# A GNN kernel's head: the first pair's transposed state made by TensorE and PSUM copies instead of a DMA transpose

## What was changed

For the first pair the fp32 state h0 is transposed by four TensorE instructions into PSUM (p_first), in two halves; ScalarE writes the fp16 high part of hT from there and VectorE the low part, and the DMA transpose of this pair is gone. ScalarE makes the high part of hN in two halves, and so does GpSimd with the low part. The copy of the first layer's transposed weight moves from ScalarE to VectorE. The maximum of w_hh is broadcast by a matmul of its own after the first layer's weights, into another bank. TensorE makes the weights of layers 3 and 4 after it has waited for both parts of hT. VectorE takes the biases ahead of the second adjacency tile and the moments of pair 3 in step 0; ScalarE takes the high part of pair 2 after the first gate r. The third load of x is no longer behind the first DMA transpose on its queue. Left out of the diff are the declarations of semaphores and the renaming of two counts.

```diff
@@ -124,7 +124,9 @@
         p_v = [p_agg[1][:, 0:G3], p_z[:, 0:G3], p_y[:, 0:G3], p_s[:, 0:G3], p_in[:, 0:G3]]
...
         p_warm = p_s[:, 0:D]
-        p_max = p_agg[0][:, 0:G3]
+        p_first = p_agg[0]
+        p_max = p_s[:, 0:2 * D]
+        p_max_hh = p_r[:, 0:D]
         s_small_in = sem("small_in")
...
@@ -291,7 +303,7 @@
             def first_features(q):
                 wait(sp, s_h0lo, q + 1)
-                wait(sp, s_ht0, 16 * q)
+                wait(sp, s_ht0, 16 * (q - 1))
                 to_features(q).then_inc(s_ht0, 16)
...
@@ -329,7 +341,6 @@
             load_first_x(2)
...
             sp.dma_start(adj_in[1][:, :, :], adj_v[1]).then_inc(s_adj_in, 16)
-            first_features(0)
             load_first_x(3)
...
@@ -347,6 +358,12 @@
                 nc.tensor.matmul(p_v[l], wlT[:, l, :], ihT[:, :], start=True, stop=True).then_inc(s_pe_setup, 1)
+            def first_transposes(c0, c1):
+
+                for c in range(c0, c1):
+                    t = nc.tensor.transpose(p_first[:, c * 128:(c + 1) * 128], h0[0][:, c, :], ident[:, :])
+                return t
+
             def keep_clock(count):
...
@@ -363,6 +380,8 @@
                 keep_clock(4)
...
                 nc.tensor.transpose(p_in[:, 0:D], w_raw[:, 0, :], ident[:, :]).then_inc(s_pe_setup, 1)
+                pe.wait_ge(s_x0_half, 1)
+                first_transposes(0, 2)
                 for l in range(1, L):
...
@@ -373,15 +392,24 @@
                 pe.wait_ge(s_small_in, 48)
...
                 pe.wait_ge(s_max, 1)
-                for i in range(3):
+                for i in range(2):
                     t = nc.tensor.matmul(p_max[:, i * D:(i + 1) * D], w_max[:, i:i + 1].to_broadcast([128, 128]),
...
                 pe.wait_ge(s_ih_copied, 1)
+                pe.wait_ge(s_wl0_copied, 1)
+                layer_weights(0)
+                pe.wait_ge(s_x0, 1)
+                first_transposes(2, 4).then_inc(s_first_t, 1)
+                pe.wait_ge(s_max, 2)
+                nc.tensor.matmul(p_max_hh, w_max[:, 2:3].to_broadcast([128, 128]), ident_b[:, :],
+                                 start=True, stop=True).then_inc(s_pe_setup, 1)
                 pe.wait_ge(s_copied, 1)
-                layer_weights(0)
-                pe.wait_ge(s_copied, 2)
-                for l in range(1, L):
+                for l in (1, 2):
+                    layer_weights(l)
+                pe.wait_ge(s_first_hi, 1)
+                pe.wait_ge(s_first_lo, 1)
+                for l in (3, 4):
                     layer_weights(l)
...
@@ -436,7 +464,10 @@
                     if k < GP:
...
                             pe.wait_ge(s_hidden, 1)
-                        wait(pe, s_ht0, 16 * (pair + 1))
+                        if k == 0:
+                            pe.wait_ge(s_first_hi, 1)
+                            pe.wait_ge(s_first_lo, 1)
+                        wait(pe, s_ht0, 16 * pair)
                         wait(pe, s_r, k)
...
@@ -517,6 +548,8 @@
                 if chunks[0] == 0:
                     wait(act, s_shift, q + 1)
+                    if q == 2:
+                        act.wait_ge(s_first_t, 1)
                     wait(act, s_h0lo, before(q))
...
@@ -543,13 +576,20 @@
                 act.dma_start(rows[0:64, :], mask_v).then_inc(s_small_in, 16)
...
                 act.dma_start(rows[67:70, :], b_hh.rearrange("(g f) -> g f", g=3)).then_inc(s_small_in, 16)
-                first_state(0, 0, range(0, 4))
-                first_hi(0, 0)
-                act.wait_ge(s_pe_setup, WL0)
-                nc.scalar.activation(wlT[:, 0, :], p_in[:, 0:D], ACT.Copy).then_inc(s_copied, 1)
+                wait(act, s_shift, 1)
+                for c in range(2):
+                    t = relu(0, 0, c)
+                t.then_inc(s_x0_half, 1)
+                act.wait_ge(s_x0_half, 1)
+                nc.scalar.activation(hN[:, 0, 0, 0:2, :], h0[0][:, 0:2, :], ACT.Copy).then_inc(s_h0hi_half, 1)
+                first_state(0, 0, range(2, 4))
+                wait(act, s_x0, 1)
+                nc.scalar.activation(hN[:, 0, 0, 2:4, :], h0[0][:, 2:4, :], ACT.Copy).then_inc(s_h0hi, 1)
                 act.wait_ge(s_pe_setup, WL)
...
                                      ).then_inc(s_copied, 1)
+                act.wait_ge(s_first_t, 1)
+                nc.scalar.activation(hT[:, 0, 0, :], p_first[:, :], ACT.Copy).then_inc(s_first_hi, 1)
                 first_state(1, 1, range(0, 4))
...
@@ -599,9 +639,9 @@
             def first_steps():
                 first_state(2, 0, range(0, 4))
-                first_hi(2, 0)
                 act.wait_ge(s_bias, 1)
                 gate_r(0)
+                first_hi(2, 0)
                 gate_z(0)
...
@@ -685,26 +725,28 @@
             def weight_scales():
                 dve.wait_ge(s_pe_setup, MAX)
-                chained(nc.vector.tensor_reduce(top[:, 0:3], p_max.rearrange("p (i c) -> p i c", i=3),
+                chained(nc.vector.tensor_reduce(top[:, 0:2], p_max.rearrange("p (i c) -> p i c", i=2),
                                                 AX.X, ALU.max))
...
                 chunk_statistics(2, 0, 0)
+                dve.wait_ge(s_pe_setup, MAX_HH)
+                mark(nc.vector.tensor_reduce(top[:, 2:3], p_max_hh, AX.X, ALU.max))
+                chunk_statistics(2, 0, 1)
                 settle()
                 mark(nc.vector.tensor_scalar(top[:, 3:4], top[:, 0:1], top[:, 2:3], 2.0 ** 100, ALU.max, ALU.min))
-                chunk_statistics(2, 0, 1)
+                dve.wait_ge(s_first_hi, 1)
+                nc.vector.tensor_tensor(hT[:, 0, 1, :], p_first[:, :], hT[:, 0, 0, :], ALU.subtract
+                                        ).then_inc(s_first_lo, 1)
                 settle()
-                mark(nc.vector.tensor_scalar(top[:, 3:4].bitcast(I32), top[:, 3:4].bitcast(I32), 0x7F800000,
-                                             None, ALU.bitwise_and))
-                chunk_statistics(2, 0, 2)
-                settle()
+                chained(nc.vector.tensor_scalar(top[:, 3:4].bitcast(I32), top[:, 3:4].bitcast(I32), 0x7F800000,
+                                                None, ALU.bitwise_and))
                 chained(nc.vector.reciprocal(top[:, 5:6], top[:, 3:4]))
...
                                         ).then_inc(s_scales, 1)
-                chunk_statistics(2, 0, 3).then_inc(s_stats_own, 1)
                 dve.wait_ge(s_scales, 2)
...
@@ -719,7 +761,7 @@
             def biases():
-                dve.wait_ge(s_pe_setup, V_0 + 2)
+                dve.wait_ge(s_pe_setup, v_done(2))
                 chained(nc.vector.tensor_copy(bias[:, :], p_rows[:, 64:70]))
...
@@ -747,15 +789,20 @@
                     moments_of(q, q)
...
                 nc.vector.tensor_reduce(w_max[:, 0:1], ih_raw, AX.XY, ALU.max, apply_absolute_value=True)
+                dve.wait_ge(s_pe_setup, IH)
+                nc.vector.tensor_copy(ihT, p_r[:, 0:G3]).then_inc(s_ih_copied, 1)
                 dve.wait_ge(s_w_in[2], 16)
-                nc.vector.tensor_reduce(w_max[:, 1:2], w_raw, AX.XY, ALU.max, apply_absolute_value=True)
+                nc.vector.tensor_reduce(w_max[:, 1:2], w_raw, AX.XY, ALU.max, apply_absolute_value=True
+                                        ).then_inc(s_max, 1)
+                dve.wait_ge(s_pe_setup, WL0)
+                nc.vector.tensor_copy(wlT[:, 0, :], p_in[:, 0:D]).then_inc(s_wl0_copied, 1)
                 dve.wait_ge(s_w_in[1], 16)
...
                                         ).then_inc(s_max, 1)
-                dve.wait_ge(s_pe_setup, IH)
-                nc.vector.tensor_copy(ihT, p_r[:, 0:G3]).then_inc(s_ih_copied, 1)
                 weight_scales()
                 adjacency_tile(0, 0)
+                chunk_statistics(2, 0, 2)
+                chunk_statistics(2, 0, 3).then_inc(s_stats_own, 1)
                 dve.wait_ge(s_whi, 1)
...
@@ -763,11 +810,10 @@
                 moments_of(2, 0)
...
                 aggregated_lo(-1)
+                biases()
                 adjacency_tile(1, 1)
-                biases()
                 dve.wait_ge(s_x_in[3], 16)
                 statistics(3, 1)
-                moments_of(3, 1)
             def result_parts(k):
@@ -907,6 +953,8 @@
                     wait(dve, s_r, k + 1)
...
                                                    ALU.add, ALU.mult).then_inc(s_t, 1)
+                if k == 0:
+                    moments_of(3, 1)
                 if 1 <= k < GP - 1:
...
@@ -934,7 +982,7 @@
             def first_sum(q):
-                wait(pool, s_ht0, 16 * (q + 1))
+                wait(pool, s_ht0, 16 * q)
                 nc.gpsimd.tensor_tensor(h[:, q, :], hT[:, q, 0, :], hT[:, q, 1, :], ALU.add).then_inc(s_h0, 1)
...
@@ -956,10 +1004,15 @@
                 scale_shift(0, 0)
                 scale_shift(1, 1)
-                first_lo(0, 0)
+                pool.wait_ge(s_h0hi_half, 1)
```

(19 more changed lines are left out.)

## The program it belongs to

```python
h = maximum(layernorm(x), 0)            # x: 32 graphs x 256 nodes x 128 features
A = (adj != 0)                          # 32 x 256 x 256
for l in range(5):
    m = einsum('bnd,de->bne', h, weight[l])
    agg = einsum('bij,bid->bjd', A, m)
    gi = agg @ w_ih.T + b_ih;  gh = h @ w_hh.T + b_hh      # each split in r, z, n
    r = sigmoid(i_r + h_r);  z = sigmoid(i_z + h_z);  n = tanh(i_n + r * h_n)
    h = (1 - z) * n + z * h
out = x + h * nodemask[..., None]
```

## The kernel as it stood

| | |
|---|---|
| time, median of 3 runs | 403.62 us (403.32 to 404.27) |
| the profiled execution's own time | 403.49 us |
| its span in the profile | 401.7 us |
| TensorE busy | 394.0 us (98%) |
| VectorE / ScalarE / GpSimd busy | 343.8 / 306.3 / 273.2 us |
| granted TensorE clock, mean of the span | 0.995 |
| TensorE busy in 0 to 6.4, 6.4 to 9.4, 9.4 to 12.9 us | 4.59, 2.66, 3.46 us |
| TensorE busy in 12.9 to 18, 18 to 22, 22 to 26 us | 5.10, 3.92, 3.88 us |
| TensorE busy in 26 to 390 us, 390 to 402 us | 364.0, 6.35 us |

### Profiler output for the unedited kernel

The page is one execution under the profiler, slowest core; times in us unless marked ns, Lnnn a source line. Parts: engine busy times, 40 slices in busy tenths (PEclk is TensorE's granted clock), DMA queues, the critical chain, the costliest instruction groups (busy, mean ns, idle before and its releaser), DMA issues.

```text
span 401.7 us, 6718 instructions
## 1 busy us (share of the span) xinstructions
PE 394.0 (98%) x2155; PEld 213.8 (53%) x2155; DVE 343.8 (86%) x638; ACT 306.3 (76%) x492; POOL 273.2 (68%) x246
## 2 busy tenths in 40 slices
PE   7999999999999999999999999999999999999994
PEld 7545555555555555555555555555555555555552
DVE  6998988888998888988998889888899778786876
ACT  4997879797877777878777787979787767777663
POOL 4697667667677577678768768776867745455645
PEclk9999999999999999999999999999999999999997
DMA  8665473736343748455453639372742543442243
GB/s 243 153 146 140 60 173 55 158 55 157 67 66 83 168 88 162 90 122 118 117 81 79 171 59 167 77 158 54 158 76 55 92 89 44 91 54 54 52 80 104
DMA packets 125155, 42.35 MB, mean 105 GB/s; under 512 B 99066, under 2 KB 125120, under 8 KB 125120
## 3 DMA queue, kind: packets, MB, share of 16 engines
q1 hardware_dynamic: 124496, 41.63, 51.1%
q10 hardware_dynamic: 620, 0.30, 0.3%
HBM read 13.34 MB, written 4.19 MB: 44 GB/s over the span
## 4 chain that ended last, share of the span: by engine, by line
PE 93%; DVE 3%; ACT 1%; DMA 1%; issue 1%; POOL 0%; DVEq 0%
PE p_agg L414 17%; PE p_r L431 8%; PE p_z L432 8%; PE p_z L433 8%; PE p_z L431 8%; PE p_r L433 8%; PE p_r L432 8%; PE p_in L433 4%; PE p_in L432 4%; PE p_in L431 4%; PE p_hn L431 4%; PE p_hn L433 4%; PE p_hn L432 4%; DMA xs<-in_x 1%; DVE stats L683 0%
## 5 line engine op out<-in xcount | busy, mean ns | idle before, releaser
L983 POOL TENSOR_TENSOR hT<-h,hT 128x512 f16<-128x512 f32 x77 | 89.6, 1164 | 108.4 <-ACT hT L597 108.4
L993 POOL TENSOR_TENSOR zh<-z,h 128x512 f32<-128x512 f32 (+1 forms) x81 | 112.2, 1385 | 4.4 <-ACT z L591 3.3
L414 PE MATMUL p_agg<-A,hN 128*128 128x256 f16 x640 | 82.9, 273 | 0.0
L537 ACT ACTIVATE agg<-p_agg 128x512 f16<-128x512 f32 x80 | 47.8, 597 | 38.0 <-PE p_agg L414 37.3
L414 PEld LDWEIGHTS p_agg<-A,hN 128*128 128x128 f16 x640 | 62.6, 98 | 24.4 <-issue 0.4
L861 DVE TENSOR_TENSOR ru<-ru,p_in 128x512 f32<-128x512 f32 (+1 forms) x81 | 55.0, 680 | 23.5 <-PE p_in L433 23.3
L591 ACT ACTIVATE z<-p_z,bias_rz,scales 128x512 f32<-128x512 f32 x79 | 61.5, 778 | 10.3 <-PE p_z L433 10.3
L584 ACT ACTIVATE ru<-p_r,bias_rz,scales 128x512 f32<-128x512 f32 x80 | 60.9, 762 | 1.8 <-PE p_r L433 1.8
L908 DVE SCALAR_TENSOR_TENSOR ru<-p_hn,bias_hn,ru 128x512 f32<-128x512 f32 x80 | 59.3, 742 | 0.7 <-ACT ru L584 0.5
L827 DVE TENSOR_TENSOR agg<-p_agg,agg 128x512 f16<-128x512 f32 x80 | 54.4, 680 | 0.9 <-ACT agg L537 0.9
L569 ACT ACTIVATE p_s<-ru,bias,scales 128x512 f32<-128x512 f32 (+1 forms) x49 | 37.9, 773 | 17.1 <-DVE ru L861 16.9
(11 more groups left out here) (137 smaller groups left out, 760.8 us busy)
## 6 DMA issues: line engine op xcount, KB each, us to landing
adj_in<-in_adj SPq DMA_DIRECT2D x16, 512.0 KB, 4.4
xs<-in_x SPq DMA_DIRECT2D x16, 256.0 KB, 4.7
out<-adj_in SPq DMA_DIRECT2D x14, 256.0 KB, 2.5
hN<-hT SPq DMA_TRANSPOSE x77, 3.1
h<-in_L_gnn_weight SPq DMA_DIRECT2D x1, 320.0 KB, 5.0
hT<-hN SPq DMA_TRANSPOSE x16, 3.0
out<-adj_in ACTq DMA_DIRECT2D x1, 256.0 KB, 2.4
out<-h SPq DMA_DIRECT2D x2, 128.0 KB, 2.3
```

Source lines behind the costliest of these rows:

```text
L414: t = nc.tensor.matmul(p_agg[w][:, b * N:(b + 1) * N], hN[:, pair, part, 2 * b + hf, :], A[:, pair, 2 * b + hf, :], start=(m == 0), stop=( ...
L983: nc.gpsimd.tensor_tensor(hT[:, pair, 1, :], h[:, pair, :], hT[:, pair, 0, :], ALU.subtract).then_inc(s_lo, 1)
L993: nc.gpsimd.tensor_tensor(zh[k % 2][:, cols], z[k % 2][:, cols], h[:, slot(k), cols], ALU.mult).then_inc(s_zh, 1)
```

## Measured

New time over old: 1.0026, so close to no change.

| | time, median | |
|---|---|---|
| before, timed beside it | 403.67 us | 403.32 to 404.35, 13 runs |
| changed kernel | 404.64 us | 404.45 to 405.96, 13 runs |
| ratio | 1.0026 | 95% interval 1.0019 to 1.0033 |

The changed kernel is 0.26% slower, about 1 us. Timed again later, it took 404.77 us beside 403.47, ratio 1.0031 (1.0019 to 1.0043). By the medians that is a loss of 0.97 and of 1.30 us; by the lowest times of each pair of kernels it is 1.13 (404.45 against 403.32) and 1.11 us (404.47 against 403.36).

What follows compares the result with a forecast made beforehand. TensorE works without a gap from 26 us to the tail, so only the first 26 us count; ScalarE's delay arrives there as about 0.9 us. 403.62 + 0.9 gives 404.5 us, between 403.0 and 405.4.

Steps and rivals of the forecast that it cites:

- That the DMA transpose frees nothing: Head, pair 0: the transpose lands at an estimated 13.6 us, its reader starts at 13.73; removal frees nothing or 0.1 us.
- The delay of ScalarE: ScalarE, head: relus of pair 1 start at 10.9 instead of 9.68 us, those of pair 2 0.6 to 1.3 us late.
- the four terms given for pair 1: ScalarE ahead of pair 1's relus: copy 0.59, halves some 0.15, wait some 0.5 us; a small copy of about 0.25 leaves.
- the two small terms: ScalarE ahead of pair 1's relus: some 0.15 us more for the halves, about 0.25 us less for a small copy.
- That no slack gives the delay back: Behind TensorE's last wait before the steady part, at 25.83 us: no slack seen to give back about 0.9 us.
- most of the delay: Share of ScalarE's delay that arrives at TensorE's last wait before the steady part: about 0.9 us.
- The way to the other side: Head: earlier biases free first gate r by 0.6 us, third x early, pair 1 less delayed; 403.0 us, no separate chance.
- the steady part begins 0.6 us earlier: End of the head, last step of the case for a faster kernel: TensorE's steady part starts 0.6 us sooner, giving 403.0 us.

## Afterwards

### Why the prediction was right, and what it missed

**Main cause.** The kernel became about 1 us slower (404.64 against 403.67 us) because ScalarE got work and a wait at 10 us, and the chain from there to the end of the head passes the delay on in full. ScalarE waits 0.57 us for TensorE's fp32 transposes, then takes 0.60 us for the fp16 copy out of PSUM, and starts the relus of pair 1 at 10.84 instead of 9.68 us. Those of pair 2 start at 16.19 instead of 15.03, and TensorE's last wait ahead of the steady part ends at 27.14 instead of 25.83 us. In the kernel before, with the DMA transpose left in place, two copies put ahead of the same relus, whose results nothing reads, cost 1.33 us: 404.80 us beside 403.47, and 404.77 for the changed kernel timed with them. So a delay of ScalarE alone is enough for a loss of this size. That the two times agree to 0.03 us is in part luck, as 0.41 us of the copies' loss arose on the way, in a shift of GpSimd that took 0.61 instead of 0.20 us. With the moments of pair 3 put back and the transposes left, 0.90 us of loss stayed; with the DMA transpose put back and the moments left late, 0.47.

**That the DMA transpose frees nothing: right.** The prediction said that it lands an estimated 13.6 us into the kernel, just ahead of a reader that starts at 13.73 us behind the aggregation. The reader then started 0.99 us after the first matmul of that aggregation (12.74); in the changed kernel it is 0.87 (13.18 to 14.05), so the DMA held it by an estimated 0.1 us. With the transpose on TensorE the same reader started later, at 14.05 us, since VectorE began the adjacency tile, which the aggregation reads, at 12.27 instead of 11.19. A latency of 3.2 us was removed, and hardly any of it was being waited for.

**The delay of ScalarE: right in place and size, with a sum that doesn't add up.** The relus of pair 1 were forecast at 10.9 us and came at 10.84; those of pair 2 were forecast 0.6 to 1.3 us late and came 1.16 us late. But the four terms given for pair 1, a copy of 0.59, halves of 0.15, a small copy less of 0.25 and a wait of 0.5 us, make 0.99, hence 10.67 and not 10.9. Measured from start to start, the wait was 0.67 (0.57 of it idle) and the copy 0.49 us, and the two small terms cancelled: the work ahead of them, ScalarE's copy of the other layers' weights, started at 9.20 us in both kernels.

**The way of the delay: through GpSimd.** ScalarE's high part of pair 1 starts at 12.84 instead of 11.68 us, so GpSimd's low part of it ends at 14.70 instead of 13.54, and the shift of pair 2, which GpSimd makes behind it, ends at 16.15 instead of 15.00. VectorE was late too: its own new part, 0.69 us for hT's low part at 10.97 us, stands in its queue, and the moments of pair 2 follow at 13.79 instead of 12.35 us. The trace says that this was covered. The small instruction on the variances that follows them ended 0.02 us after GpSimd's low part in both kernels, at 14.72 and 13.56 us, and so took 0.52 and 0.81 us. The same instruction for pair 3 took 0.17 us with GpSimd at rest, in the kernel before with only the moments moved. From these numbers VectorE would have been done at an estimated 14.37 us, so that a ScalarE without the extra work would have brought the shift of pair 2 forward by an estimated 0.35 us and no more, as VectorE would then have set the pace. In the changed kernel the two were not tried apart.

**That no slack gives the delay back: right.** ScalarE stood idle for 0.58 us at 13.2 us in the kernel before, which could be taken for slack. It is not: there the shift of pair 2 ended at 15.00 us and the relus of pair 2 started at 15.03, so they waited for GpSimd and not for ScalarE's queue. With 1.04 us of copies ahead, 1.25 us of idle time stood in front of these relus, since what they wait for had moved too.

**The moments of pair 3: missed.** The sum of the prediction had no term for their move into the first step of VectorE. By itself, in the kernel before, this move cost 0.48 us (403.87 against 403.39 us): the shift of pair 3 started at 20.52 instead of 19.86 us and took 0.67 instead of 0.20, and ScalarE waited 0.41 us for it. With the DMA transpose put back but the moments still late, 0.47 us of loss remained; with both put back it was gone (403.27 us against 403.47, ratio 0.9992, interval 0.9983 to 1.0001).

**The total: 404.5 us forecast, 404.64 measured.** The forecast let "most of the delay" arrive, 0.9 us. All of it arrived, and two moves without a term nearly cancelled behind it. Between the start of the relus of pair 2 and that of pair 3 lie 5.90 us in the kernel before and 6.04 in the changed one. With the moments put back it is 5.65, with or without the transposes, so the late moments add 0.39 us and the remaining moves take off 0.25. In all eight traces TensorE's last wait ends 4.89 to 4.91 us after the first relus of pair 3. 1.16 + 0.39 - 0.25 makes 1.30 us, and the last wait moved by 1.31. The medians lost 0.97 and 1.30 us, the lowest times 1.13 and 1.11. The times settle the moments' share in the changed kernel less well than the traces do: against the 0.90 us that stayed without them, the medians put it between 0.07 and 0.40. The close total thus owes something to luck.

**The way to the other side: real, but small.** The prediction's strongest case for a faster kernel was that earlier biases free the first gate r by 0.6 us. With the transpose and the moments put back, gate r did start at 16.63 instead of 17.25 us, but the biases are only half of the reason. In the kernel before they were ready at 17.11 us, and ScalarE took gate r at 17.25 behind the high part of pair 2 (16.71); only with this part moved behind gate r as well could it come sooner. That second move has a price: GpSimd's low part of pair 2 starts at 17.99 instead of 17.42 us, the shift of pair 3 at 20.50 instead of 19.86, and the relus of pair 3 wait for it. They start at 20.73 instead of 20.93 us, and TensorE's last wait ended only 0.19 us sooner, at 25.64 us. So the step "the steady part begins 0.6 us earlier" would have failed even without the delay of ScalarE.

The Trainium skill, "VectorE: DVE Perf Modes", section "Rules for kernel authors", advises TensorE for a 128x128 transpose if a PSUM destination is fine. This case shows the condition at work: the four transposes followed each other by 0.11 us in each half, but the data were wanted in SBUF as two fp16 parts, and the way out of PSUM cost 0.60 us of ScalarE, which is on the path, and 0.69 us of VectorE.

### What to carry to other kernels

Before a latency is removed, look at what its reader waits for last: here a transfer of 3.2 us ended just ahead of a matmul that had other reasons to start when it did. Work taken off a DMA queue lands on an engine, so price it on that engine's queue, and test the price by itself with copies that nothing reads, put into the unchanged kernel; then look in the trace whether the delay came through unchanged. Idle time in front of an instruction is slack only if what it waits for stays where it is. And every moved line of a rearrangement deserves its own term in the sum, small ones on the way to a scale or a shift too.

### What the runs showed of the hardware

A vector addition over two columns took 1.15 us in the kernel before and 0.16 us in the changed one. The timeline before, VectorE and GpSimd:

```profile
15.82 1.16 POOL L938 TENSOR_TENSOR h<-hT 128x512 f32<-128x512 f16 x1 [0.82 <-DVE A L835]
15.85 1.15 DVE L724 TENSOR_TENSOR bias_rz<-bias 128x2 f32<-128x2 f32 x1
```

The same instruction in the changed kernel:

```profile
16.01 0.16 DVE L766 TENSOR_TENSOR bias_rz<-bias 128x2 f32<-128x2 f32 x1
```

Before, it began 0.03 us after a large addition of GpSimd and ended 0.02 us after it; in the changed kernel GpSimd starts its addition only at 16.98 us. The Trainium skill, "GPSIMD Engine Reference", section "1. Specifications", says that GpSimd shares its SBUF interfaces with VectorE and contends with VectorE instructions that run in a two-port mode or have two SBUF inputs; this instruction has two, and the trace agrees. In three of the eight traces it started beside GpSimd's addition and took 1.14 or 1.15 us, in the five others 0.16. By itself this gains nothing for the first gate r, as ScalarE's high part of pair 2 stood ahead of the gate until 17.25 us.

It holds the other way round too. GpSimd's shift, 128x4, took 0.20 us at other times. Where it started 0.06 to 0.12 us after VectorE had begun an adjacency tile, as for pair 3 in the changed kernel, it took 0.61 or 0.67 us and ended 0.05 to 0.07 us after the tile:

```profile
21.46 0.68 DVE L881 TENSOR_SCALAR A<-adj_in 128x1024 f16<-128x1024 f32 x1
21.53 0.67 POOL L1000 TENSOR_TENSOR shift<-minus_mean,rstd 128x4 f32<-128x4 f32 x1
```
